# Row maxima joined by single-input reduces, in a two-layer transformer kernel with routed experts

### Which function is being tuned?

```python
for layer in (0, 1):
    x = x + attention[layer](layernorm(x))   # 16 heads, causal, softmax over keys
    x = x + experts[layer](layernorm(x))     # top 2 of 8, 128 -> 256 -> 128, weighted sum
# layer 0 fills masked scores with -10000 (finite), layer 1 with -inf
# experts: gate logits -> top_k(2) -> softmax of the two -> weighted sum of the two experts
```

### What was edited?

`neg_max` gets one slot per query tile and piece, with the unused pieces holding the floor (in layer 1 a value of 3e38, written once at the layer's start). The join, its negative and the high half are three minimum reduces over the same three pieces; the low half is a sum reduce over the pair of `neg_m`. The one-hot rows are summed by a reduce; the start row of each expert is added to the counts by one more matmul against a constant, so that the row number is one reduce; the odds are summed with a constant 1 by a reduce.

```diff
-        neg_max = sb("neg_max", [P, RING, 3, HEADS])
-        neg_m = sb("neg_m", [P, RING, TILES, HEADS])
+        neg_max = sb("neg_max", [P, RING, TILES, 3, HEADS])
+        neg_m = sb("neg_m", [P, RING, TILES, HEADS, 2])
...
+            nc.gpsimd.memset(neg_max[:, :, 0, 1:3, :], FLOOR)
+            link(nc.gpsimd.memset(neg_max[:, :, 1, 2, :], FLOOR))
+            nc.gpsimd.affine_select(out=neg_max[:, :, 1, 2, :], in_=neg_max[:, :, 1, 2, :], compare_op=ALU.not_equal, fill=3e38,
+                                    base=-(P - 1), pattern=[[0, RING], [0, HEADS]], channel_multiplier=1).then_inc(masks_ok, 1)
+            for e in range(EXPERTS):
+                ins = nc.gpsimd.memset(expert_rows[:, :, e:e + 1], float(STRIDE // P * e))
...
+                        nc.tensor.matmul(out, ones_b[:, :], expert_rows[:, :, :].rearrange("p t e -> p (t e)"), start=False, stop=False, skip_group_check=True)
...
-                    nc.vector.tensor_tensor(taken[:, b.ring, 1:3, :], hot[:, 0, :, :], hot[:, 1, :, :], ALU.add).then_inc(R["taken_ok"], 1)
+                        nc.vector.tensor_reduce(taken[:, b.ring, 1:3, :], hot[:, :, :, :].rearrange("p s t e -> p t e s"), AX.X, ALU.add).then_inc(R["taken_ok"], 1)
...
-                    nc.vector.tensor_reduce(rank[:, :, :], place[:, :, :, :], AX.X, ALU.add).then_inc(R["rank_ok"], 1)
-                    after(dve, R["rank_ok"], b, 1, 1, base)
-                    nc.vector.scalar_tensor_tensor(out=row_at[:, b.ring, :, :], in0=pick_f[:, :, :].rearrange("p t s -> p s t"), scalar=float(STRIDE), in1=rank[:, :, :],
-                                                   op0=ALU.mult, op1=ALU.add).then_inc(R["row_ok"], 1)
+                        nc.vector.tensor_reduce(row_at[:, b.ring, :, :], place[:, :, :, :], AX.X, ALU.add).then_inc(R["row_ok"], 1)
...
-                            nc.vector.tensor_scalar(m[:, 0, :], nm[:, 0, :], FLOOR, None, ALU.min)
-                            nc.vector.scalar_tensor_tensor(out=m[:, 1, :], in0=nm[:, 1, :], scalar=floor1[:, 0:1], in1=nm[:, 2, :], op0=ALU.min, op1=ALU.min).then_inc(S["nm_ok"], 1)
-                        else:
-                            nc.vector.tensor_copy(m[:, 0, :], nm[:, 0, :])
-                            nc.vector.tensor_tensor(m[:, 1, :], nm[:, 1, :], nm[:, 2, :], ALU.min).then_inc(S["nm_ok"], 1)
+                        after(dve, S["mt_ps"], at(3), 1, 1, base)
+                        nc.vector.tensor_reduce(m[:, :, :, 0], pieces, AX.X, ALU.min)
+                        nc.vector.tensor_reduce(m[:, :, :, 1].bitcast(F32R), pieces, AX.X, ALU.min, negate=True)
+                        nc.vector.tensor_reduce(m_pad[:, :, 96:P:2], pieces, AX.X, ALU.min).then_inc(S["nm_ok"], 1)
                         after(dve, S["nm_ok"], b2, 1, 1, base)
-                        after(dve, S["mt_ps"], at(3), 1, 1, base)
-                        nc.vector.tensor_copy(m_pad[:, :, 96:P:2], m).then_inc(S["mh_ok"], 1)
-                        after(dve, S["mh_ok"], b2, 1, 1, base)
-                        nc.vector.tensor_tensor(m_pad[:, :, 97:P:2], m, m_pad[:, :, 96:P:2].bitcast(F32), ALU.subtract).then_inc(S["m_ok"], 1)
+                            nc.vector.tensor_reduce(m_pad[:, :, 97:P:2], m, AX.X, ALU.add).then_inc(S["m_ok"], 1)
...
-                        nc.vector.tensor_scalar(both_odds[:, :], odds[:, :], 1.0, None, ALU.add).then_inc(R["sum_ok"], 1)
+                        nc.vector.tensor_reduce(both_odds[:, :], odds[:, :, :], AX.X, ALU.add).then_inc(R["sum_ok"], 1)
```

More of the change, by code:

```diff
@@ L139, in build @@
         row_shift = sb("row_shift", [P, TILES])
-        neg_max = sb("neg_max", [P, RING, 3, HEADS])
-        neg_m = sb("neg_m", [P, RING, TILES, HEADS])
+        neg_max = sb("neg_max", [P, RING, TILES, 3, HEADS])
+        neg_m = sb("neg_m", [P, RING, TILES, HEADS, 2])
         m_pad = sb("m_pad", [P, TILES, P], F32R)
-        floor1 = sb("floor1", [P, 1])
         fill_bias = sb("fill_bias", [P, 1])
@@ L179, in build @@
         place = sb("place", [P, PICKS, TILES, EXPERTS])
-        rank = sb("rank", [P, PICKS, TILES])
+        expert_rows = sb("expert_rows", [P, TILES, EXPERTS], BF16)
         row_at = sb("row_at", [P, RING, PICKS, TILES], U32)
-        odds = sb("odds", [P, TILES])
+        odds = sb("odds", [P, TILES, 2])
         both_odds = sb("both_odds", [P, TILES])
@@ L246, in build @@
             v_ps v_ok s_ps s_max m_ok mt_ps m_rep st_ps p_exp p_sel pv_ok o_rows_ok ot_ps o_norm_ok
-            t2_ps o_t_ok y_ps x_ok u_ps c_ok cu_ok os_ok b_ok st_ok ag_ok nm_ok mh_ok rd_ok""".split()
+            t2_ps o_t_ok y_ps x_ok u_ps c_ok cu_ok os_ok b_ok st_ok ag_ok nm_ok rd_ok""".split()
         S = {n: sem("a_" + n) for n in names + ["r_ok"]}
         rnames = """shift_ok xn_ok t_ps rt_ok lg_ps lg_ok top_ok pick_ok pick_f_ok hot_ok taken_ok next_ok
-            odds_ok sum_ok id_ok g_ok tail_ok pos_ps place_ok rank_ok row_ok""".split()
+            odds_ok sum_ok id_ok g_ok tail_ok pos_ps place_ok row_ok""".split()
         R = {n: sem("r_" + n) for n in rnames}
@@ L268, in build @@
         masks_ok, consts_dve, kz_ok = sem("masks_ok"), sem("consts_dve"), sem("kz_ok")
-        kz_zero, causal_ok = sem("kz_zero"), sem("causal_ok")
+        kz_zero, causal_ok, no_floor = sem("kz_zero"), sem("causal_ok"), sem("no_floor")
         b_v_wide, b_v_ps, b_out_ok = sem("b_v_wide"), sem("b_v_ps"), sem("b_out_ok")
@@ L489, in _ @@
                                     base=0, pattern=[[-1, P]], channel_multiplier=1).then_inc(masks_ok, 1)
-            link(nc.gpsimd.memset(floor1[:, :], FLOOR))
-            nc.gpsimd.affine_select(out=floor1[:, :], in_=floor1[:, :], compare_op=ALU.not_equal, fill=3e38,
-                                    base=-(P - 1), pattern=[[0, 1]], channel_multiplier=1).then_inc(masks_ok, 1)
+            nc.gpsimd.memset(neg_max[:, :, 0, 1:3, :], FLOOR)
[4 more added lines that the diff above has]
+                ins = nc.gpsimd.memset(expert_rows[:, :, e:e + 1], float(STRIDE // P * e))
+            ins.then_inc(lanes_ok, 1)
             for r in range(RING):
@@ L689, in attention @@
                             after(act, S["cu_ok"], at(2 + RING), 1, 1, base)
-                            nc.scalar.activation(c_fill[:, b2.ring, :, :], neg_m[:, b2.ring, :, :], ACT.Exp, bias=fill_bias[:, :], scale=SCALE)\
+                            nc.scalar.activation(c_fill[:, b2.ring, :, :], neg_m[:, b2.ring, :, :, 0], ACT.Exp, bias=fill_bias[:, :], scale=SCALE)\
                               .then_inc(S["c_ok"], 1)
@@ L702, in attention @@
                         for t in range(TILES):
-                            ins = nc.scalar.activation(odds[:, t:t + 1], top[:, t, 0:1], ACT.Exp, scale=-1.0, bias=top[:, t, 1:2])
+                            ins = nc.scalar.activation(odds[:, t, 0:1], top[:, t, 0:1], ACT.Exp, scale=-1.0, bias=top[:, t, 1:2])
                         ins.then_inc(R["odds_ok"], 1)
@@ L931, in attention @@
                         if b6.least == 0 and layer == 0:
-                            pe.wait_ge(lanes_ok, 2)
+                            pe.wait_ge(lanes_ok, 4)
                         after(pe, R["next_ok"], b6, 1, 1, base)
@@ L1004, in _ @@
             nc.vector.memset(mv[:, :, :, :], 1.0)
+            nc.vector.memset(odds[:, :, :], 1.0)
             nc.vector.memset(taken[:, :, :, :], 0.0).then_inc(dve_chain, 1)
@@ L1085, in choose @@
                     after(dve, R["hot_ok"], b, 1, 1, base)
-                    nc.vector.tensor_tensor(taken[:, b.ring, 1:3, :], hot[:, 0, :, :], hot[:, 1, :, :], ALU.add).then_inc(R["taken_ok"], 1)
+                    with nc.allow_low_precision(reason="counts of at most 2 rows are exact"):
+                        nc.vector.tensor_reduce(taken[:, b.ring, 1:3, :], hot[:, :, :, :].rearrange("p s t e -> p t e s"), AX.X, ALU.add).then_inc(R["taken_ok"], 1)
                     after(dve, R["taken_ok"], b, 1, 1, base)
@@ L1097, in rows_of @@
                     after(dve, R["place_ok"], b, 1, 1, base)
-                    nc.vector.tensor_reduce(rank[:, :, :], place[:, :, :, :], AX.X, ALU.add).then_inc(R["rank_ok"], 1)
-                    after(dve, R["rank_ok"], b, 1, 1, base)
-                    nc.vector.scalar_tensor_tensor(out=row_at[:, b.ring, :, :], in0=pick_f[:, :, :].rearrange("p t s -> p s t"), scalar=float(STRIDE), in1=rank[:, :, :],
-                                                   op0=ALU.mult, op1=ALU.add).then_inc(R["row_ok"], 1)
+                    with nc.allow_low_precision(reason="row numbers under 2 ** 17 are exact"):
+                        nc.vector.tensor_reduce(row_at[:, b.ring, :, :], place[:, :, :, :], AX.X, ALU.add).then_inc(R["row_ok"], 1)
                 def attention(at, slot, ahead=None):
@@ L1113, in maximum @@
                             after(dve, S["s_ps"], b, UNITS, u + 1, base)
-                            nc.vector.tensor_reduce(neg_max[:, b.ring, kind, g * SLOTS:(g + 1) * SLOTS], ps[:, BS[u % 3], :].rearrange("p (c k) -> p c k", c=SLOTS),
```

(26 more changed lines are left out.)

### What does the profiler show before the change?

One profiled execution on the slowest core, in us unless ns is written; L12 is line 12 of the kernel. 1 busy time (PEld: TensorE's weight loads), 2 busy tenths in 40 slices (PEclk: granted clock), 3 DMA queues, 4 the chain that ended last, 5 costly groups with the idle time before them and its releaser, 6 DMA issues.

```text
span 1695.9 us, 48447 instructions
## 1 busy us (share of the span) xinstructions
PE 1478.4 (87%) x13174; PEld 1223.8 (72%) x13175; DVE 1297.5 (77%) x3778; ACT 1059.8 (62%) x2437; POOL 1143.3 (67%) x1640
## 2 busy tenths in 40 slices
PE   2999999999999749999479999999999974999980
PEld 1687778777777538888357777777777753999970
DVE  4789999999999745555267999999999965555544
ACT  3577777777777626666347777777777762555540
POOL 4357777777777747777535787787878774666660
PEclk9999999999999959999779999999999996999995
DMA  6111212121212033333122223222222212322219
GB/s 185 55 55 59 70 56 70 55 69 56 68 57 68 21 104 97 96 96 109 56 75 72 83 79 85 72 85 74 82 79 76 76 48 89 89 87 84 85 42 296
DMA packets 150457, 138.38 MB, mean 82 GB/s; under 512 B 23566, under 2 KB 139164, under 8 KB 150368
## 3 DMA queue, kind: packets, MB, share of 16 engines
q1 hardware_dynamic: 131808, 102.36, 21.8%
q0 software_dynamic: 17408, 33.87, 6.1%
q10 hardware_dynamic: 1152, 1.07, 0.2%
HBM read 46.58 MB, written 42.37 MB: 52 GB/s over the span
## 4 chain that ended last, share of the span: by engine, by line
PE 46%; DVE 21%; issue 15%; POOL 8%; DMA 4%; SPq 3%; ACT 2%; DVEq 1%; POOLq 0%; ACTq 0%
DVE neg_max L1114 8%; PE ps L832 7%; PE ps L967 6%; PE ps L846 6%; PE ps L807 6%; POOL back_dram L594 4%; PE ps L805 4%; PE ps L983 4%; SPq L397 2%; PE ps L975 2%; PE ps L896 2%; DVE m_pad L1149 2%; POOL rows_dram L543 1%; DMA probs<-back_dram 1%; DVE stats L1047 1%
## 5 line engine op out<-in xcount | busy, mean ns | idle before, releaser
L634 ACT ACTIVATE probs<-ps 128x512 f32<-128x512 f32 x768 | 453.6, 603 | 138.6 <-PE ps L832 129.2
L1114 DVE TENSOR_REDUCE neg_max<-ps 128x4 f32<-128x512 f32 x768 | 503.0, 680 | 20.2 <-PE ps L807 17.5
L807 PE MATMUL ps<-kz,q_stack 96*128 96x512 f32 x768 | 422.6, 554 | 0.0
L551 POOL TENSOR_SCALAR_AFFINE_SELECT probs<-probs 128x512 f32<-128x512 f32 x512 | 319.6, 640 | 146.0 <-ACT probs L634 140.3
L594 POOL DMA_INDIRECT back_dram<-probs x288 | 283.2, 983 | 159.2 <-issue 118.5
L832 PEld LDWEIGHTS ps<-q_stack,kz 128*128 128x128 f32 x2048 | 332.2, 191 | 54.0 <-ACT probs L634 11.5
L832 PE MATMUL ps<-q_stack,kz 128*128 128x256 f32 (+1 forms) x2048 | 358.2, 277 | 2.6 <-ACT probs L634 1.6
L543 POOL DMA_INDIRECT rows_dram<-x_row,row_at x256 | 261.8, 1023 | 50.9 <-issue 47.6
L846 PE MATMUL ps<-probs,v_pad 128*32 128x256 f32 (+1 forms) x4096 | 219.5, 332 | 3.3 <-POOL probs L551 3.3
L805 PE MATMUL ps<-mask_b,ident_b 128*128 128x512 bf16 x512 | 201.4, 393 | 14.1 <-DMA kz<-halves 7.7
L983 PE MATMUL ps<-w_down,probs 128*128 x1152 | 159.3, 281 | 6.1 <-ACT probs L724 4.6
(11 more groups left out here) (173 smaller groups left out, 3154.2 us busy)
## 6 DMA issues: line engine op xcount, KB each, us to landing
kz<-halves SPq DMA_DIRECT2D x768, 32.0 KB
q_stack<-halves SPq DMA_DIRECT2D x192, 128.0 KB
probs<-rows_dram SPq DMA_DIRECT2D x144, 130.0 KB
y_back<-back_dram SPq DMA_DIRECT2D x64, 128.0 KB
probs<-back_dram SPq DMA_DIRECT2D x16, 512.0 KB, 6.9
back_dram<-probs POOLq DMA_INDIRECT x288
rows_dram<-x_row,row_at POOLq DMA_INDIRECT x256, 2.4
out<-X SPq DMA_DIRECT2D x8, 512.0 KB, 6.1
```

The costliest lines, as they stand in the source:

```text
L551: nc.gpsimd.affine_select(out=view, in_=view, compare_op=ALU.is_ge, fill=0.0, base=0, pattern=[[0, SLOTS], [1, P]], channel_multiplier=-1) ...
L634: nc.scalar.activation(dst, ps[:, BT[u % 2], :].rearrange("p (c q) -> p c q", q=SEQ if kind < 2 else P), ACT.Exp, scale=SCALE)\
L807: nc.tensor.matmul(bank, q_stack[0:96, b.ring, g, qt * P:(qt + 1) * P], kz[0:96, b.ring, g * SLOTS:(g + 1) * SLOTS, kt * P:(kt + 1) * P], ...
L1114: nc.vector.tensor_reduce(neg_max[:, b.ring, kind, g * SLOTS:(g + 1) * SLOTS], ps[:, BS[u % 3], :].rearrange("p (c k) -> p c k", c=SLOTS), ...
```

### What were the times without the change?

| | before |
|---|---|
| median of 3 runs | 1700.09 us (1699.32 to 1700.18) |
| the profiled execution | 1697.62 us, its span 1695.9 us |
| granted TensorE clock, mean | 0.95 |
| TensorE matmul busy | 1478.4 us (87%) |
| VectorE busy | 1297.5 us (77%) |
| ScalarE busy | 1059.8 us (62%) |
| GpSimd busy | 1143.3 us (67%) |
| chain that ended last, by engine | TensorE 46%, VectorE 21%, issue 15%, GpSimd 8% |

### What happened to the run time?

Faster: a run takes 1.5% less time than it did.

The changed kernel takes 1674.22 us (1673.81 to 1675.72), the kernel before 1699.99 us, as medians of four runs each: a ratio of 0.9851, 95% interval 0.9834 to 0.9868, or 25.8 us less.

The account below looks back on a forecast made before the run. TensorE's own work was taken as the floor: 23.8 us of idle in the windows make about 30 us in all, of which 26 us go after the matmul and some remaining waits, giving 1674 us, between 1658 and 1690.

Parts of the forecast that it names:

- The sum: 23.8 us of window idle make about 30 us in all; matmul paid, some waits left, 26 us go.
- TensorE's own work is the floor, so its idle time is the gain: Both attention stages: TensorE busy 393.4 of 400 and 432.8 of 450 us; gain mostly its idle 6.6 and 17.2 us.
- The idle time lies largely where TensorE waits for the transposed maxima, behind the chain that the change rewrites: Transpose at L816, released by VectorE's low halves (L1156); rewritten chain saves 0.9 us per batch in layer 0, somewhat less in layer 1.
- The row numbers and the sum of odds shorten VectorE's work by about half a microsecond per batch: VectorE's row numbers and sum of odds: its work shortens further, by about half a microsecond per batch.
- Reduces over 96 elements take about 0.25 us and are not held: Maxima's chain on VectorE: three such reduces make 0.76 us where three old instructions took 1.66.
- the forecast's way to a slower kernel: 96-element reduces held like L1149, 715 ns each: chain grows 0.5 us per batch, kernel about 1725 us; slower 0.04.
- The added matmul costs some 2 us in all: Added matmul of 16 columns: three neighbours advance the chain of waits by 0.08 us together, so 64 cost some 2 us.

Follow-up runs that it names:

- the routing's part of the change alone: The changed kernel with the maxima's part undone; one-hot sum, row numbers with the added matmul, and sum of odds stay: 1680.03 us, 0.9888 of the kernel before.

### Why the time was forecast, and which step was wrong

The forecast was 1674 us, between 1658 and 1690, and the kernel took 1674.22 us. The sum was right, one step under it was not. That it came within 0.3 us is luck: nothing in the sum fixed how much of the idle time would come back.

*TensorE's own work is the floor, so its idle time is the gain.* Right. In two windows, 100 to 500 us in layer 0 and 900 to 1350 us in layer 1, its idle time fell from 23.8 to 4.9 us, and the time by 25.8 us over all 64 batches. Since the sum was taken from TensorE's idle time, and not from VectorE's savings, it came out right although the path to that idle time was not the one named.

*The idle time lies largely where TensorE waits for the transposed maxima, behind the chain that the change rewrites.* This step failed. It holds for layer 0 only: there that wait was 6.5 of the 6.6 us of idle time in the window, and with the four reduces of the maxima alone put into the kernel before, layer 0 went from 513.8 to 506.0 us, its whole gain. In one batch of the kernel before, the four old instructions of the join ran from 298.52 to 300.62 us; the new ones ran from 313.33 to 314.18 in one of the kernel after, 0.85 us where it was 2.10. But layer 0 is 7.9 of the 25.8 us. In layer 1 TensorE stood at the transpose of the normalized input, behind ScalarE, for 11.6 us of the window and at that of the maxima, behind VectorE, for 1.1; the wait from which the step was read was taken from 300 to 340 us, in layer 0 alone.

*The row numbers and the sum of odds shorten VectorE's work by about half a microsecond per batch.* As a mean of both layers this is about right: 0.39 and 0.19 us by the means of all 64 instructions. But most of it lies in layer 1 (0.63 and 0.44 us, against 0.16 and 0.01 in layer 0), and its place was not weighed. The main cause of the measured outcome is here: with the routing's part of the change alone the kernel took 1680.03 us, three quarters of the gain, and layer 1 got all its 17.7 us; with the old row numbers put back alone into the changed kernel it took 1685.77 us, and 14.1 of these 17.7 us were lost again. One instruction on four elements took 0.63 us in layer 1 of the kernel before and 1.10 us in that run; in the changed kernel it is gone, and the reduce that stood ahead of it writes the row numbers itself, in the same 0.19 us.

The reason that it counts there and not elsewhere is its place. ScalarE makes the high halves of q and k and VectorE the low ones. The row numbers stand between these low halves and the next batch's statistics, in a loop over VectorE, GpSimd and ScalarE that has about half a microsecond to spare in layer 1 of the changed kernel: five added reduces, 0.92 us in that stretch, cost 13.9 / 32 = 0.43 us per batch. The same reduces ahead of the low halves cost nothing that the runs can tell, as VectorE waits there for ScalarE anyway. This also accounts for the join, which shortens VectorE's work ahead of the low halves in layer 1 (in one batch 1.82 us became 0.86) and brought only 4.8 us there by itself: VectorE then waited 17.7 us of the window for ScalarE at the low halves, against 1.5 before, and the row numbers took 1.10 us. In layer 0 the old row numbers were not held (162 ns), and the added reduces cost 0.6 us in all.

*Reduces over 96 elements take about 0.25 us and are not held.* Right: 254 to 263 ns, the longest of the first one 268. So the forecast's way to a slower kernel, reduces held like the cast at 715 ns, did not come about.

*The added matmul costs some 2 us in all.* About right: in the chain of waits after, it adds 0.02 to 0.03 us per batch, 1.6 us for 64.

What made the old instructions slow was, by the traces, GpSimd. In the kernel before, all 52 casts that took over 0.25 us ended 0.02 to 0.09 us behind the end of a GpSimd instruction, and none of the 12 shorter ones ended within 0.13 us behind one; all 25 such sums of odds and all 29 such instructions of the row numbers ended within 0.06 us of one, though many short ones of the row numbers did too. (The end of the first of two selects on end is taken at half their time.) The cast of one batch in layer 0 started at 299.84 and ended at 300.39 us, GpSimd's pair of selects at 300.34. The Trainium skill, SBUF — State Buffer, section "Who interferes with whom", states that VectorE instructions with two SBUF inputs contend with GpSimd instructions that read SBUF, that copies, casts and `tensor_scalar` instructions can do so in their two-port modes, and that a `tensor_reduce` never does on this chip. By that rule the change swaps contending forms for free ones, and the traces agree: 161 to 1245 ns for the row numbers' two-input instruction over the runs, 259 to 268 for the first reduce. That GpSimd is the holder rests on these coinciding ends; a kernel without GpSimd's work was not tried. Nor were the new row numbers tried alone in the kernel before; that they carry layer 1's gain rests on the runs with the old ones put back and with the routing's part alone.

### What carries over to other kernels?

Look at the mean of tiny VectorE instructions by stage: one that takes 0.6 us for four elements in one stage and 0.16 in another is being held by something, and a reduce with a single input, which was not held here, may be a way out. Then ask where it stands: follow the chain from one batch to the next, find the instruction at which the engine waits for another, and count only what is saved in the stretch behind that wait. A sum built on the idle time of the engine that is the floor can come out right with the wrong path; read the waits of every stage before naming the cause.

### What did the runs show of the hardware that was not expected?

A held instruction can wait for two GpSimd instructions on end. With the old row numbers put back into the changed kernel, those of one batch met the first of two selects at 1207.30 us, 0.08 us into it, and were done only 0.02 us after the second, 1.17 us later. It is not always so: in one batch of the kernel before, row numbers that started 0.02 us into a pair of selects (at 1267.36 us) were done after 0.65 us, about when the first of the pair ended. And the hold moves with the schedule: in layer 1 the same unchanged instruction took 628 ns in the kernel before and 1100 ns once the join alone was made faster; in a batch of that run it met the pair of selects near its start (0.08 us in), in a batch of the kernel before later (0.68 us in). The unchanged sum of odds fell from 582 to 156 ns.

Five reduces on end, 0.25 us each by their rows, occupied VectorE for 0.92 us, 0.17 us from start to start: for these reduces, a row's duration is longer than what the instruction adds to the engine's work.
